# The first layer's attention output product in two halves of heads, with its transposes through a bank that is free

## The chip, the cores and the metric
The kernel runs on one NeuronCore of a Trainium2 chip. The metric is the device time in microseconds. The engines are TensorE (PE: matmuls and transposes; PEld: its weight loads), VectorE (DVE), ScalarE (ACT), GpSimd (POOL) and SyncE (SP, which issues the DMAs). They run side by side and wait for each other through semaphores only.

## What is computed
Two post-norm transformer layers on x of 4 batches x 512 tokens x 256 features, f32. Cut to the part that the change touches, the first layer:

```
x = layernorm(x + attention(x))      # 16 heads of 16, 4 key/value heads
x = layernorm(x + ffn(x))
# attention: encoded = softmax(q k^T) v, put together to 256 columns per token;
#            its result is encoded @ out_kernel
# ffn: _qdot rounds both operands to float8 e4m3:
ff_gate = _qdot(x, w_gating[0]); ff1 = _qdot(x, w_gating[1])
outputs = _qdot(gelu(ff_gate) * ff1, w_linear)
```

The second layer (a gated linear attention of 16 heads in 8 pairs, and a second feed-forward block) starts when the first is done for the first batch.

## The kernel before
A batch's 512 tokens are four chunks of 128; x and enc are kept with tokens on the partitions, and what a matmul contracts over must be turned, features on the partitions. PSUM is eight banks of 128 x 512 f32.

**Attention, layer one.** It runs in 16 units (4 batches x 4 key heads). A unit has eight steps: `scores` (L1417) into bank pairs 0-1 and 2-3, ScalarE's exponential `act_exp` (L499) of 128x1024 into `probs`, and for each pair of steps `encoded` (L1427) into bank 4 for even and bank 5 for odd units. VectorE's `take_enc` (L869) copies the unit's output, TensorE's `turn_enc` turns it in its own bank (L1435), VectorE's `normalise_enc` divides by the sums (L875, L878) into `enc`, 64 columns a unit. Two units fill one half (128 columns) of enc.

**End of a batch.** `turn_enc_t` (L1439) waits for all four units, turns both halves of enc into banks 6 and 7 (8 transposes, L1445); `act_enc_t` (L513, L515) copies both; `project_out0` (L1449, L1453) makes eight f32 products, each two records in the profile, into the same banks. VectorE adds x (`front_residual`, L884), and does statistics, variance, POOL's power (L251) and `normalise` (L258 to L274). `round_x` (L886) casts x to f8 (L889) and to bf16 (L893). SP turns the bf16 x with a DMA transpose (`turn_x_b16`, L327 to L331), and that is what `up0` (L1473) waits for.

**Feed-forward, layer one.** Its matmuls for batch f are spread by hand over the attention units of batch f+1: `up0` slices 0 to 7 (L1469) in banks 6 and 7, each rounded to bf16 by VectorE (L902). The gelus (L526) stand after the batch's last exponential on ScalarE, and need another table than the exponentials. VectorE's `multiply` (L907) and `round_hid` (`hid_magics` and `add_and_take`, L914 to L925) follow in the next batch's stream, and TensorE's `down0` after that. The order on VectorE around a batch's start is `enter_ffn0` (L936), on ScalarE the loop over units (L538), on TensorE the loop at L1602 on.

**After batch 3** there is no attention to hide in. TensorE turns layer two's first x (`turn_x`, L1502) and makes its first queries and keys (`first_queries_and_keys`, L1550) between the last unit's end and the product. The bf16 x is turned by TensorE there (`turn_last_x`, L1462) and copied by ScalarE (L519); up and down products of batches 3 and 2 alternate (`tail_up0`, `tail_down0`), with ScalarE rounding (L563) and taking the gelu of each slice. The weights of layer two are split into two f16 parts in between by `act_w1_high` (L510) and `w1_low` (L934).

Every order is written out by hand. Each engine executes its own list strictly in order, so a wait at the head of one stops all that is behind it. SP's list holds the loads of layer two's weight parts (`load_part`, L316), with the three DMA transposes of x between them.

Of the kernel before, what the change touches and what calls it, by code (L numbers as in the profile page):

```python
# [7 lines left out]
TOK = 128  # L8
# [17 lines left out]
def build_program(nc, a, out):  # L26
# [7 lines left out]
    with ctx:  # L34
# [47 lines left out]
        x_b16 = region_a[:, 15616:16128].bitcast(bf16)  # L82
        x_b16_c = x_b16.rearrange("p (k c n) -> p c k n", k=KT, c=NCH)
# [94 lines left out]
        def view_a(words, k=None):  # L178
# [23 lines left out]
            x_f8_ready x_b16_ready xb_turned xt_b16_loaded xt_b16_ready up0_done gate_up_rounded tail_rounded gelu_ready hid_ready  # L202
# [16 lines left out]
         x_f8_ready, x_b16_ready, xb_turned, xt_b16_loaded, xt_b16_ready, up0_done,  # L219
# [76 lines left out]
        def _(sp):  # L296
# [36 lines left out]
            def next_part(i):  # L333
                sp.wait_ge(w1_split, i - 1)
                load_part(i)

            next_part(2)
            turn_x_b16(0)
            next_part(3)
            turn_x_b16(1)  # L340
            next_part(4)
            next_part(5)
# [5 lines left out]
            turn_x_b16(2)  # L348
            for i in range(PAIRS - 2, PAIRS):
                next_part(i)  # L350
# [104 lines left out]
        def _(act):  # L455
# [61 lines left out]
            def act_xt_b16(bank):  # L517
                act.wait_ge(xb_turned, 1)
                nc.scalar.copy(xt_b16.rearrange("p k t -> p (k t)"), ps[:, bank, :].bitcast(bf16)).then_inc(xt_b16_ready, 1)  # L519
# [185 lines left out]
            act_xt_b16(4)  # L705
# [47 lines left out]
        def _(dve):  # L753
# [133 lines left out]
            def round_x(f):  # L887
# [3 lines left out]
                if f:  # L891
                    dve.wait_ge(xt_b16_loaded, f * 16)
# [1141 lines left out]
```

## Time and profile before
| | us |
|---|---|
| Median of 3 runs (lowest, highest) | 1138.2 (1137.06, 1142.48) |
| Profiled execution, its own time | 1146.02 |
| Its span | 1144.2 |
| TensorE busy | 1075.7 (94%) |
| VectorE busy | 858.8 (75%) |
| ScalarE busy | 608.6 (53%) |
| GpSimd busy | 104.7 (9%) |

The first layer takes roughly the first 290 us of the span, the second the rest. All times below are us from the start of the span. "Busy" leaves out waits; a row's idle time in square brackets is what the engine waited just before, with whom it waited for. The granted clock (PEclk) is 1.00 at 2.4 GHz and 0.50 at 1.2 GHz; a value between is a mean over a stretch that has both.

### The profile page before, as it was taken

The page shows a single profiled execution, that of the slowest core. Times are in us where ns is not written, and L with a number is a line of the kernel's source. Part 1 is how long each engine was busy: PE and PEld are TensorE (multiplying, and loading weights), DVE is VectorE, ACT ScalarE, POOL GpSimd, SP SyncE. Part 2 cuts the span into 40 slices and gives each one's busy share as a digit, 9 for nine tenths or more (in the row PEclk, how much of TensorE's full clock was granted, in tenths as well). Part 3 has the DMA queues.
Part 4 walks back from the last instruction along what each step waited for, and adds up shares of the span by engine and source line. Part 5 has one row for each costly group of instructions (what it writes and reads, how often), then busy time and mean ns, then how long its engine had stood idle before and what let it go on. Part 6 is the DMA issues. An engine that isn't in the chain of part 4 may idle for free.

```text
span 1144.2 us, 23535 instructions
## 1 busy us (share of the span) xinstructions
PE 1075.7 (94%) x8667; PEld 683.1 (60%) x8680; DVE 858.8 (75%) x1768; ACT 608.6 (53%) x1865; POOL 104.7 (9%) x67
## 2 busy tenths in 40 slices
PE   6788888896899999999999999999999999899998
PEld 4423233243566767766666867676866767666665
DVE  5985576777888888688888478888578888576445
ACT  4886787775555554155555155555245555333332
POOL 2100000000230100101010000101000102200001
PEclk8899998998999999999999999999999999999999
DMA  5221102020100001000001000000002002001111
GB/s 202 86 69 42 33 10 84 10 65 1 74 2 1 0 0 20 1 2 1 0 0 19 2 1 1 0 0 18 2 1 80 1 0 55 1 1 19 37 37 38
DMA packets 24786, 29.04 MB, mean 25 GB/s; under 512 B 19472, under 2 KB 20496, under 8 KB 23824
## 3 DMA queue, kind: packets, MB, share of 16 engines
q1 hardware_dynamic: 24720, 28.13, 7.8%
q8 instruction: 44, 0.72, 0.3%
q14 instruction: 22, 0.18, 0.1%
HBM read 21.05 MB, written 2.10 MB: 20 GB/s over the span
## 4 chain that ended last, share of the span: by engine, by line
PE 72%; DVE 16%; issue 4%; ACT 4%; DMA 1%; POOL 1%; DVEq 0%; POOLq 0%; ACTq 0%
PE ps L1533 12%; PE ps L1518 10%; PE ps L1812 7%; PE ps L1936 6%; PE ps L1774 5%; PE ps L1944 3%; PE ps L1757 3%; DVE region_b_sb L1124 3%; PE ps L1685 2%; PE ps L1427 2%; PE ps L1732 2%; PE ps L1673 2%; PE ps L1768 2%; PE ps L1469 2%; ACT region_b_sb L620 2%
## 5 line engine op out<-in xcount | busy, mean ns | idle before, releaser
L1533 PE MATMUL ps<-region_a_sb 128*128 (+1 forms) x768 | 186.5, 379 | 0.6 <-ACT region_b_sb L578 0.6
L499 ACT ACTIVATE region_b_sb<-ps 128x1024 f32<-128x1024 f32 x128 | 123.2, 1025 | 35.9 <-PE ps L1417 35.8
L1518 PE MATMUL ps<-region_a_sb 128*128 128x512 f16 x564 | 127.5, 379 | 1.6 <-DVE region_b_sb L1058 1.2
L584 ACT ACTIVATE region_b_sb<-ps 128x256 f32<-128x256 f32 x128 | 51.9, 405 | 130.9 <-PE ps L1533 130.9
L1533 PEld LDWEIGHTS ps<-region_a_sb 128*128 128x128 f16 x768 | 72.3, 98 | 69.4 <-issue 5.3
L1080 DVE RECIPROCAL region_b_sb<-region_b_sb 128x512 f32<-128x512 f32 x32 | 107.3, 3353 | 1.1
L415 POOL TENSOR_TENSOR region_b_sb<-region_b_sb,half_sb 128x8 f32<-128x8 f32 x32 | 52.4, 1636 | 546.0 <-DVE region_b_sb L1085 546.0
L609 ACT ACTIVATE region_a_sb<-ps 128x128 f32<-128x128 f32 x256 | 66.9, 282 | 47.8 <-PE ps L1774 47.8
L1518 PEld LDWEIGHTS ps<-region_a_sb 128*128 (+1 forms) x564 | 55.1, 98 | 61.2 <-DVE region_b_sb L1058 1.7
L620 ACT ACTIVATE region_b_sb<-ps,region_b_sb 128x64 f32<-128x64 f32 x256 | 77.8, 334 | 18.1 <-DVE region_b_sb L1155 16.0
L1812 PE MATMUL ps<-w_out_sb,region_b_sb 128*128 128x256 f16 x768 | 85.6, 273 | 0.0
L1936 PE MATMUL ps<-region_a_sb 128*128 128x512 f16 x384 | 83.7, 379 | 0.1
L1812 PEld LDWEIGHTS ps<-w_out_sb,region_b_sb 128*128 128x128 f16 x768 | 75.2, 98 | 10.2 <-issue 1.7
L1094 DVE SCALAR_TENSOR_TENSOR region_a_sb<-ps,region_b_sb 128x128 f32<-128x128 f32 x256 | 71.4, 344 | 7.9 <-POOL region_b_sb L415 7.0
L1427 PE MATMUL ps<-region_b_sb 128*32 128x512 f32 x512 | 69.7, 617 | 1.5 <-ACT region_b_sb L499 1.5
L1058 DVE SCALAR_TENSOR_TENSOR region_b_sb<-region_b_sb,ps 128x256 f32<-128x256 f32 x128 | 52.9, 414 | 17.1 <-ACT region_b_sb L585 17.1
L1936 PEld LDWEIGHTS ps<-region_a_sb 128*128 128x128 f16 x384 | 37.5, 98 | 44.9 <-DVE region_b_sb L1342 0.9
L1774 PE MATMUL ps<-region_b_sb 128*128 128x128 f32 x512 | 63.9, 279 | 0.0
L1774 PEld LDWEIGHTS ps<-region_b_sb 128*128 128x128 f32 x512 | 61.1, 195 | 0.9 <-DVE region_b_sb L1244 0.5
L740 ACT ACTIVATE region_b_sb<-ps,region_b_sb 128x512 f32<-128x512 f32 x32 | 22.0, 687 | 71.8 <-PE ps L1936 71.8
L1342 DVE SCALAR_TENSOR_TENSOR region_b_sb<-ps,region_b_sb 128x512 f32<-128x512 f32 x32 | 24.0, 751 | 46.2 <-PE ps L1936 44.1
L594 ACT CAST region_b_sb<-ps 128x1024 f32 (+1 forms) x32 | 34.0, 1062 | 46.2 <-PE ps L1673 46.2
(197 smaller groups left out, 2054.1 us busy)
## 6 DMA issues: line engine op xcount, KB each, us to landing
w_out_sb<-in_w_all SPq DMA_DIRECT2D x16, 448.0 KB, 4.0
region_b_sb<-in_x_t SPq DMA_DIRECT2D x4, 512.0 KB, 3.7
x_sb<-in_x SPq DMA_DIRECT2D x1, 2048.0 KB, 8.0
region_b_sb<-in_w_ff SPq DMA_DIRECT2D x2, 1024.0 KB, 8.5
region_b_sb<-in_w_out SPq DMA_DIRECT2D x1, 2048.0 KB, 8.0
region_a_sb<-in_w_ug SPq DMA_DIRECT2D x1, 2048.0 KB, 7.8
out_x<-x_sb SPq DMA_DIRECT2D x3, 512.0 KB, 2.6
w_out_sb<-in_w_ff SPq DMA_DIRECT2D x1, 1024.0 KB, 11.9
```

What stands on the lines that cost most here:

```text
L499: nc.scalar.activation(probs[:, s % 4], ps[:, 2 * (s % 2):2 * (s % 2) + 2, :], ACT.Exp).then_inc(exp_done, 1)
L609: last = nc.scalar.activation(og[:, c, h, :], ps[:, 6 + h, c * DV:(c + 1) * DV], ACT.Square, accum_out=ssq1[:, 2 * c + h:2 * c + h + 1])
L620: last = nc.scalar.activation(pv[:, w], ps[:, turned + 1, w], ACT.Exp, bias=top[:, g:g + 1], scale=-1.0, accum_out=total[:, g:g + 1])
L1058: nc.vector.scalar_tensor_tensor(gs[j][:, c, :], tanh_g[:, c % 2], 1.0, ps[:, c % 2, 256:512], ALU.add, ALU.mult).then_inc(gate_ready, 1)
L1080: nc.vector.reciprocal(cinv, csum).then_inc(cinv_ready, 1)
L1094: last = nc.vector.scalar_tensor_tensor(og[:, c, h, :], ps[:, 6 + h, c * DV:(c + 1) * DV], gain[:, g:g + 1], gs[j][:, c, h * DV:(h + 1) * DV],
L1427: last = nc.tensor.matmul(ps[32 * g:32 * g + 32, 4 + u % 2, :], v_all[:, b, k, sc, :], probs[:, 2 * (sc % 2) + g // 2, g % 2, :], start=(s ...
L1518: last = nc.tensor.matmul(ps[:, bank, :], columns_of(w, k, p, n * 128, 128), xp[:, k, :], start=(i == 0), stop=(i == len(products) - 1))
L1533: last = nc.tensor.matmul(ps[:, c % 2, :], xp[:, k, c * TOK:(c + 1) * TOK], columns_of(w, k, p, QKS, VG), start=(i == 0), stop=(i == len(p ...
L1774: last = nc.tensor.matmul(place(c, h), am[j][:, h, c, :], v1[j][:, c, h * DV:(h + 1) * DV], start=False, stop=(c == NCH - 1))
L1812: last = nc.tensor.matmul(ps[:, 4 + c // 2, (c % 2) * C:(c % 2 + 1) * C], o[:, h, c * TOK:(c + 1) * TOK], w_out1[:, w, h * C:(h + 1) * C], ...
L1936: last = nc.tensor.matmul(ps[:, 7 - 2 * (m % 2) - g, :], w[:, k, g * FF + m * 128:g * FF + (m + 1) * 128], xp[:, k, :], start=(i == 0), st ...
```

## The change
The product is made per half k of enc. The first half is turned (`turn_enc_t(b, 0)`) as soon as three units are normalised, ahead of the turn of the last unit; the second after it. Both go through bank 4. Each half has its own copy on ScalarE. Products of half 0 stand around the second turn. ScalarE's order around it is new: in batch 0 the next batch's first two exponentials stand between the two copies, in the others the copies stand between gelus. In the last batch the first queries and keys stand behind the product. `turn_x_b16` is TensorE's in every batch: it stands behind the fourth step pair of the next batch's first unit, into bank 6, and ScalarE copies after the second exponential of the second unit. SP's three DMA transposes are gone. In the last batch, VectorE's `enter_ffn0` has the residual, statistics and variance ahead of all roundings of the hidden layer but the first one's magic numbers. The bf16 x is stored in the order of x.

```diff
 # SP
-            def turn_x_b16(f):
-                sp.wait_ge(x_b16_ready, f + 1)
-                if f:
-                    sp.wait_ge(up0_done, f * FT)
-                sp.dma_start(xt_b16.rearrange("p k (c t) -> p (k c) t", t=TOK), x_b16, transpose=True).then_inc(xt_b16_loaded, 16)
...
 # ScalarE
-            def act_enc_t(f):
-                act.wait_ge(enc0_turned, f + 1)
-                nc.scalar.copy(enc_ts[f], ps[:, 6:8, :]).then_inc(enc0_t_ready, 1)
+            def act_enc_t(f, k):
+                act.wait_ge(enc0_turned, KT * f + k + 1)
+                nc.scalar.copy(enc_ts[f][:, k, :], ps[:, 4, :]).then_inc(enc0_t_ready, 1)
...
                 for s in range(PAIRSTEPS):
-                    if u or s >= 2:
+                    if u not in (0, KV) or s >= 2:
                         act_exp(u, s)
+                    if b and (k, s) == (1, 1):
+                        act_xt_b16(b - 1)
...
                 if k == KV - 1 and b == 0:
                     act_w1_high(0)
-                    act_enc_t(0)
+                    act_enc_t(0, 0)
+                    act_exp(KV, 0)
+                    act_exp(KV, 1)
+                    act_enc_t(0, 1)
                 elif k == KV - 1:
                     for m in range(FT):
-                        if b == BATCH - 1 and m == FT // 2 - 1:
+                        if m == (2 if b == BATCH - 1 else 3):
+                            act_enc_t(b, 0)
+                        if b == BATCH - 1 and m == 3:
                             act_turn_x(2)
-                        if m == FT // 2:
-                            act_enc_t(b)
+                        if m == 6:
+                            act_enc_t(b, 1)
...
 # VectorE, enter_ffn0
                 if f:
                     multiply(f - 1, 0)
                     multiply(f - 1, 1)
-                    round_hid(f - 1, 0)
+                    hid_magics(f - 1, 0)
+                    if not turn_x:
+                        add_and_take(f - 1, 0)
                     multiply(f - 1, 2)
                     multiply(f - 1, 3)
+                front_residual(f)
+                statistics()
+                variance()
+                if turn_x:
+                    add_and_take(f - 1, 0)
+                elif f:
+                    multiply(f - 1, 4)
+                    multiply(f - 1, 5)
+                normalise()
+                round_x(f)
                 if turn_x:
                     multiply(f - 1, 4)
                     multiply(f - 1, 5)
                     round_hid(f - 1, 1)
                     multiply(f - 1, 6)
                     multiply(f - 1, 7)
-                front_residual(f)
-                statistics()
-                variance()
-                if turn_x:
-                    hid_magics(f - 1, 2)
-                elif f:
-                    multiply(f - 1, 4)
-                    multiply(f - 1, 5)
-                normalise()
-                round_x(f)
-                if turn_x:
-                    add_and_take(f - 1, 2)
+                    round_hid(f - 1, 2)
                     round_hid(f - 1, 3)
...
 # TensorE
-            def turn_enc_t(f):
-                pe.wait_ge(enc_done, f * KV + KV)
-                if f:
-                    pe.wait_ge(gate_up_rounded, f * FT)
-                for k in range(KT):
-                    for c in range(NCH):
-                        last = nc.tensor.transpose(ps[:, 6 + k, c * TOK:(c + 1) * TOK], enc[:, c, k * 128:(k + 1) * 128],
-                                                   ident[:, :])
+            def turn_enc_t(f, k):
+                pe.wait_ge(enc_done, f * KV + KV - 1 + k)
+                for c in range(NCH):
+                    last = nc.tensor.transpose(ps[:, 4, c * TOK:(c + 1) * TOK], enc[:, c, k * 128:(k + 1) * 128], ident[:, :])
                 last.then_inc(enc0_turned, 1)
...
+            def project_out0(f, k, chunks):
+                pe.wait_ge(enc0_t_ready, KT * f + k + 1)
+                for c in chunks:
+                    last = nc.tensor.matmul(ps[:, 6 + c // 2, (c % 2) * C:(c % 2 + 1) * C],
+                                            enc_ts[f][:, k, c * TOK:(c + 1) * TOK], w_out0[:, k, :],
+                                            start=(k == 0 and c % 2 == 0), stop=(k == KT - 1 and c % 2 == 1))
...
+            def turn_x_b16(f, bank=6):
+                pe.wait_ge(x_b16_ready, f + 1)
                 for k in range(KT):
                     for c in range(NCH):
                         last = nc.tensor.transpose(ps[:, bank, :].bitcast(bf16)[:, k * T + c * TOK:k * T + (c + 1) * TOK],
-                                                   x_b16_c[:, c, k, :], identb[:, :])
+                                                   x_b16[:, c, k * 128:(k + 1) * 128], identb[:, :])
...
+                    if b and (k, sc) == (0, 3):
+                        turn_x_b16(b - 1)
...
                 if k == KV - 1:
+                    turn_enc_t(b, 0)
                     if b == BATCH - 1:
                         turn_x(2)
                     turn_enc(u)
-                    if b == 0:
+                    if b:
+                        pe.wait_ge(gate_up_rounded, b * FT)
+                    else:
                         pe.wait_ge(consts_loaded, 4 * 16)
                         pe.wait_ge(last_k_copied, 1)
+                    project_out0(b, 0, (0, 1))
+                    turn_enc_t(b, 1)
+                    project_out0(b, 0, (2, 3))
+                    project_out0(b, 1, range(NCH))
                     if b == BATCH - 1:
                         first_queries_and_keys(False)
-                    turn_enc_t(b)
-                    if b == BATCH - 1:
                         first_queries_and_keys(True)
-                    project_out0(b)
```

## Rows read from the trace of the kernel before

**Rows 1.** The page: shares of the span in the chain that ended last.
```profile
PE 72%; DVE 16%; issue 4%; ACT 4%; DMA 1%; POOL 1%; DVEq 0%; POOLq 0%; ACTq 0%
```

**Rows 2.** The chain, end of batch 0: start us, us, what.
```profile
92.55 1.08 PE ps L1445 x8
93.65 1.02 ACT region_a_sb L515
94.71 5.42 PE ps L1453 x16
...
107.50 3.20 DMA region_b_sb<-region_a_sb
```

**Rows 3.** Timeline, end of batch 0: start us, us, engine, line, operation, [idle before].
```profile
88.61 1.69 ACT L510 ACTIVATE region_a_sb<-w_out_sb 128x1792 f16<-128x1792 f32 x1
90.24 0.69 DVE L869 COPY region_b_sb<-ps 128x512 f32<-128x512 f32 x1 [0.75 <-PE ps L1427]
90.99 0.66 PE L1435 MATMUL ps<-ident_sb,region_b_sb 128*128 128x128 f32 x4 [0.81 <-DVE region_b_sb L869]
91.97 0.42 DVE L878 TENSOR_TENSOR region_b_sb<-ps,region_b_sb 128x256 f32<-128x256 f32 x1
...
100.23 1.22 DVE L884 TENSOR_TENSOR x_sb<-x_sb,ps 128x1024 f32<-128x1024 f32 x1 [5.89 <-PE ps L1453]
100.48 10.34 ACT L499 ACTIVATE region_b_sb<-ps 128x1024 f32<-128x1024 f32 x11 [3.98 <-PE ps L1417]
...
106.54 1.07 PE L1427 MATMUL ps<-region_b_sb 128*32 128x512 f32 x8
106.78 0.69 DVE L893 CAST region_a_sb<-region_a_sb 128x1024 bf16<-128x1024 fp8e4 x1
```

**Rows 4.** Windows: from:to, us; PE, PEld, DVE, ACT, POOL busy (records); PEclk, DMA, GB/s.
```profile
90.20:94.71 4.51, 1.72 (x12) 1.28 (x13) 3.31 (x4) 1.16 (x3) 0.00 (x0) 1.00 0.02 5
94.71:100.05 5.34, 5.34 (x16) 4.10 (x17) 0.00 (x0) 1.79 (x2) 0.00 (x0) 0.68 0.54 173
...
196.30:202.31 6.01, 6.01 (x16) 4.63 (x17) 1.08 (x3) 5.25 (x7) 0.00 (x0) 0.60 0.00 0
253.42:257.14 3.72, 3.72 (x16) 2.95 (x16) 3.62 (x9) 3.72 (x6) 0.00 (x0) 1.00 0.02 4
255.05:258.59 3.54, 3.10 (x15) 2.01 (x14) 3.44 (x10) 3.54 (x5) 0.00 (x0) 1.00 0.00 0
259.00:266.00 7.00, 0.04 (x2) 0.01 (x1) 6.35 (x20) 0.59 (x1) 1.12 (x1) 0.75 0.00 1
```

**Rows 5.** Timeline of ScalarE, end of batch 1.
```profile
141.90 1.01 ACT L515 COPY region_a_sb<-ps 128x1024 f32<-128x1024 f32 x1 [2.34 <-PE ps L1445]
...
145.01 1.28 ACT L499 ACT_TABLE_LOAD   x1
...
148.73 10.34 ACT L499 ACTIVATE region_b_sb<-ps 128x1024 f32<-128x1024 f32 x11 [0.49 <-PE ps L1417]
```

**Rows 6.** Timeline, end of batch 2 and its first up product.
```profile
195.23 1.01 ACT L515 COPY region_a_sb<-ps 128x1024 f32<-128x1024 f32 x1 [2.78 <-PE ps L1445]
...
202.75 10.35 ACT L499 ACTIVATE region_b_sb<-ps 128x1024 f32<-128x1024 f32 x11 [1.17 <-PE ps L1417]
...
214.90 1.49 PE L1469 MATMUL ps<-region_b_sb 128*128 128x512 bf16 x3 [2.87 <-DMA region_b_sb<-region_a_sb]
```

**Rows 7.** Timeline, end of batch 3.
```profile
247.34 1.09 PE L1502 MATMUL ps<-ident_sb,xs_sb 128*128 128x128 f32 x8
...
249.54 1.90 PE L1550 MATMUL ps<-region_a_sb 128*128 128x512 f16 x8
...
258.59 1.22 DVE L884 TENSOR_TENSOR x_sb<-x_sb,ps 128x1024 f32<-128x1024 f32 x1
...
266.00 1.03 PE L1462 MATMUL ps<-identb_sb,region_a_sb 128*128 128x128 bf16 x8 [6.96 <-DVE region_a_sb L893]
...
267.07 1.01 ACT L519 COPY region_b_sb<-ps 128x1024 bf16<-128x1024 bf16 x1 [7.48 <-PE ps L1462]
```

More of the change, by code:

```diff
@@ L81, in build_program @@
         x_f8 = region_a[:, 15360:15616].bitcast(f8)
-        x_b16 = region_a[:, 15616:16128].bitcast(bf16)
-        x_b16_c = x_b16.rearrange("p (k c n) -> p c k n", k=KT, c=NCH)
+        x_b16 = region_a[:, 15616:16128].bitcast(bf16).rearrange("p (c n) -> p c n", c=NCH)
         w_lin0 = view(FT * C // 2).bitcast(bf16).rearrange("p (k n) -> p k n", k=FT)
@@ L326, in _ @@
             load_part(1)
-            def turn_x_b16(f):
-                sp.wait_ge(x_b16_ready, f + 1)
-                if f:
-                    sp.wait_ge(up0_done, f * FT)
-                sp.dma_start(xt_b16.rearrange("p k (c t) -> p (k c) t", t=TOK), x_b16, transpose=True).then_inc(xt_b16_loaded, 16)
-            def next_part(i):
+            for i in range(2, PAIRS - 2):
                 sp.wait_ge(w1_split, i - 1)
                 load_part(i)
[L337 to L342, printed above, removed]
             sp.dma_start(gnorm[:, :], a["gnorm"]).then_inc(wo_loaded, 16)
@@ L890, in round_x @@
                 dve.wait_ge(x_f8_ready, f + 1)
-                if f:
-                    dve.wait_ge(xt_b16_loaded, f * 16)
-                nc.vector.tensor_copy(x_b16_c, x_f8.rearrange("p (c k n) -> p c k n", c=NCH, k=KT)).then_inc(x_b16_ready, 1)
+                nc.vector.tensor_copy(x_b16.rearrange("p c n -> p (c n)"), x_f8).then_inc(x_b16_ready, 1)
             def tail_residual(f):
@@ L1437, in turn_enc @@
                 last.then_inc(enc_turned, 1)
-            def turn_enc_t(f):
-                pe.wait_ge(enc_done, f * KV + KV)
-                if f:
-                    pe.wait_ge(gate_up_rounded, f * FT)
-                for k in range(KT):
-                    for c in range(NCH):
-                        last = nc.tensor.transpose(ps[:, 6 + k, c * TOK:(c + 1) * TOK], enc[:, c, k * 128:(k + 1) * 128],
-                                                   ident[:, :])
-                last.then_inc(enc0_turned, 1)
-            def project_out0(f):
-                pe.wait_ge(enc0_t_ready, f + 1)
-                for c in range(NCH):
-                    for k in range(KT):
-                        last = nc.tensor.matmul(ps[:, 6 + c // 2, (c % 2) * C:(c % 2 + 1) * C],
-                                                enc_ts[f][:, k, c * TOK:(c + 1) * TOK], w_out0[:, k, :],
-                                                start=(k == 0), stop=(k == KT - 1))
-                last.then_inc(out0_done, 1)
-            def turn_last_x(bank):
-                pe.wait_ge(x_b16_ready, BATCH)
+            def turn_enc_t(f, k):
+                pe.wait_ge(enc_done, f * KV + KV - 1 + k)
+                for c in range(NCH):
+                    last = nc.tensor.transpose(ps[:, 4, c * TOK:(c + 1) * TOK], enc[:, c, k * 128:(k + 1) * 128], ident[:, :])
+                last.then_inc(enc0_turned, 1)
+            def project_out0(f, k, chunks):
[4 more added lines that the diff above has]
+                                            start=(k == 0 and c % 2 == 0), stop=(k == KT - 1 and c % 2 == 1))
+                if k == KT - 1:
+                    last.then_inc(out0_done, 1)
+            def turn_x_b16(f, bank=6):
+                pe.wait_ge(x_b16_ready, f + 1)
                 for k in range(KT):
@@ L1900, in _ @@
             first[2]()
-            turn_last_x(4)
-            pe.wait_ge(xt_b16_ready, 1)
+            turn_x_b16(BATCH - 1, 4)
+            pe.wait_ge(xt_b16_ready, BATCH)
             tail_up0(0)
```

18 lines of the change are left out of this document (8 added, 10 removed).

## The prediction
> **What bounds the kernel now.** I read the chain of waits first, for the shares [rows 1]: TensorE 72%, VectorE 16%. The change touches only the first layer, so I then read the chain and the timeline around the end of each batch's attention. The reader is to see a string of short steps that wait for each other at the end of batch 0: VectorE copies the unit's output, TensorE turns it, VectorE divides (done at 91.97 + 0.42 = 92.39) [rows 3], TensorE turns all of enc (1.08), ScalarE copies 1.02, and only then do the 16 product matmuls run, 5.42 us [rows 2]. VectorE's residual starts at 100.23, ScalarE's exponentials resume at 100.48, the rounded x is ready at 107.47 [rows 3], and its DMA transpose takes until 107.50 + 3.20 = 110.70 [rows 2]. Then I looked at the granted clock [rows 4]: 0.68 during the product of batch 0 and 0.60 in batch 2 (5.34 and 6.01 us), 1.00 in batch 3, where the same 16 matmuls take 3.72 us. Ahead of the slow one TensorE was busy 1.72 of 4.51 us; ahead of the quick one stand dense query and key matmuls [rows 7]. So the product costs 232 ns a record at the 2.4 GHz level and up to 1.7 us (batch 0) and 2.3 us (batch 2) more where the clock has dropped to 1.2 GHz for part of it.
>
> **The change, batch 0.** Time is counted from the end of unit 3's last product at 90.18 (VectorE's copy starts at 90.24 [rows 3]).
> Now: copy 0.69, turn 0.66, divide 0.7, turn 1.08, ScalarE copy 1.02, product 5.42, with the gaps between them 9.9 us.
> After: the first half is turned at once into bank 4 (4 transposes, half of 1.08, 0.55), under VectorE's copy. ScalarE ends its weight rounding at 90.30 [rows 3], copies the half (half of 1.02 and some for the start, 0.6 by estimate; between 0.5 and 1.02) by 91.5. The unit's turn still ends at 91.65. Two calls of the product (4 records, 0.93) cover the division until 92.6; second turn 0.55 to 93.15; two more calls 0.93 to 94.1 cover ScalarE's second copy (to 93.95: it sits behind two exponentials of 0.94, from 10.34 for 11 [rows 3], work that it did anyway); four calls 1.86 end at 95.95. TensorE is almost never idle in these 5.8 us, so I take 232 ns a record. The product ends 4.1 us earlier. With the clock low as now (338 ns) it would be 2.4 us. I take 4.1: the nearest row is batch 3's, whose product follows dense work.
> Scores, exponentials and the residual all move by that 4.1 us.
>
> **x turned by TensorE.** x_b16 is ready at 107.47, unit 4's last product ends at 107.61 [rows 3]: both move together, so TensorE's 8 transposes (1.03 [rows 7]) start without a wait. Queued behind them are the next scores, and behind those the exponentials. ScalarE's copy of x (1.01 [rows 7]) stands after the second exponential of the unit, waits some 0.65 us for the turn, and so the next exponential comes 1.7 us late. But before, TensorE waited for the DMA: x ready 107.47, first up product after 110.70 [rows 2], say 110.8. After: second exponential done at 100.48 + 8 × 0.94 = 108.0 less 4.1 = 103.9, turn until 104.6, copy until 105.6, exponential 106.5, scores, up product at 106.95, against 110.8 less 4.1 = 106.7. The change from DMA to TensorE costs 0.2 us there; its bounds are a gain of 1.3 (nothing of it on the path) and a loss of 1.7 (all of the delay). Batch 0 gives 3.9. SP's queue only loses three transposes; the loads behind them come no later.
> The Trainium skill ("TensorE: Matmul & The Clock Gate", Part 4, PE-mode transpose) measures about 275 ns for one such transpose in a kernel, so by it, taken one after another, 8 would be an estimated 2.2 us and the three batches would give 3.5 us less. The row has 8 in 1.03 us, since they overlap, and I go by the row.
>
> **Batch 1.** ScalarE becomes the bound. It is idle 2.34 us before its enc copy at 141.90, then has four tanh-gelus (some 0.55 each, between the copy's end and 145.01), a table load of 1.28 and two exponentials, and is idle 0.49 again before the one at 148.73 [rows 5]. After, the two copies (1.2 for 1.01) are interleaved with the gelus, and of the idle 2.34 about 0.3 is left (the second half turn ends at 141.5, worked out as in batch 0): 2.34 − 0.3 − 0.2 = 1.9, and the 0.49 behind late scores goes but for 0.1. Gain 2.3. The product ends 4.1 earlier, but 2 us of it waits for ScalarE. Less 0.2 for x: 2.1.
>
> **Batch 2.** The same, with a longer slow product (6.01 [rows 4]) that goes to 3.72. ScalarE is idle 2.78 before its copy and 1.17 before the exponential at 202.75 [rows 6]: 2.78 + 1.17 − 0.5 − 0.2 = 3.3, so that one starts at 199.45. Here the DMA transpose came late: the first up product ran at 214.90, after 2.87 us of idle, and its records shown took 1.49, up to 216.39 [rows 6]. Without the DMA it starts at 106.95 − 96.4 (the exponential after the product in batch 0) = 10.55 after 199.45, at 210.0, and ends at 211.0. VectorE's rounding of it follows at once and bounds the next 10 us. Gain 5.4.
>
> **Batch 3.** The product ends at 257.14 [rows 4], VectorE's residual starts at 258.59 [rows 7], late by its own roundings. After: the turn of layer two's x (1.09), which starts as the unit's last product ends (247.34 [rows 7]), stands behind the first half turn (0.55); 247.34 + 0.55 + 1.09 + 0.66 = 249.7 is the end of the unit's turn; then calls 0.93, turn 0.55, calls 0.93, a wait of 0.3 for ScalarE's gelus, calls 1.86: done about 254.3. VectorE reaches it in time, since most of the 3.44 us that it was busy ahead of it [rows 4] comes later now, and so does an add-and-take (1.4 by estimate). The residual at 254.3, statistics, variance, POOL's power (filled by the 1.4), normalise and two casts take 7.4 (258.59 to 266.00 [rows 7]) and end at 261.8 against 265.9: 4.1 earlier. The roundings pushed behind are then done at about 270.1, some 0.4 later than now; the down products need them one by one from 268 on. ScalarE's pace of the tail (a rounding and a gelu per slice) then moves as a whole by 4.1. The query and key matmuls (1.90 [rows 7] and half as many again) move behind the product and end at 257.3; ScalarE is then in its weight roundings, as now. TensorE's idle 7 us before turning x [rows 4] shrinks to 3, with the clock probably still falling; bounds for that are 0 and 1.4 more. I take 0.
>
> **Sum.** 3.9 + 2.1 + 5.4 + 4.1 = 15.5 us. Against it stand new holes of TensorE in batches 1 and 2: product done about 1.2 us before the first exponential after the table load, and 0.5 after it. A drop of the clock there would make attention, paced by ScalarE (0.94 per exponential, two per scores and product), TensorE's instead: product and scores, 1.67 for two exponentials of 1.88, would take up to twice that (estimate). I put 1.4 us in all on it. 15.5 − 1.4 = 14.1. The span of the profile is 1144.2 and its time 1146.0; the same run would be 1132. The median of the runs is 1138.2, and the second layer, 850 us of the span, is untouched, so 1138.2 − 14.1 = 1124.1.
>
> **The rivals.**
> 1. The clock falls all the same, in the products or after them. For: ahead of the product of batch 3 now stand 12 transposes and waits (some 2.2 us), where before the matmuls were dense up to it; and the holes above. Against: in batch 0 the gaps are filled. Then batch 0 gives 2.4, batch 1 2.1 − 1.4, batch 2 4.4 − 1.4, batch 3 4.1 − 1.4: 8.8, so 1129.4.
> 2. ScalarE's delay by the copy of x (1.7 us a batch, three batches) isn't absorbed. For: exponentials run back to back, 10.34 us for 11 [rows 3]. Against: from the first up product on, ScalarE waits for TensorE. 15.5 − 3 × 1.5 = 11, less 1.4: 1128.6.
> 3. The last batch's gain is lost where layer two begins, by a load or by roundings now later. For: VectorE's roundings end 0.4 later than now. Against: the load of layer two's weights follows the last down product and moves with it. 14.1 − 4.1 = 10.0: 1128.2.
> 4. Slower. TensorE's turn of x stands in order in the attention stream; today SP waits for x and TensorE goes on. If VectorE's chain to x_b16 comes late by W in each of three batches, scores and exponentials stop for W. It is even with today at W = 14.1/3 = 4.7 us and slower by 0.5% from W = 6.6. At W = 8 it is 1138.2 − 14.1 + 24 = 1148. Against: the chain is 7.2 us from residual to x [rows 3], and its order on VectorE in batches 0 to 2 is the same.
> 5. No gain that can be measured: ScalarE's work, 3 us more of copies, sets the whole first layer. 1136. Against: its idle of 2.34 and of about 4 us in the ends of the batches.
>
> **How the numbers follow.** Forecast 0.55, rival 1 0.17, rival 2 0.10, rival 3 0.08, rival 5 0.06, rival 4 0.04. The likeliest gives 1124.1. Range 1118 to 1133: the low end takes a held clock in the tail (1.4), no holes (1.4) and the x edit at its better bound (1.5 in two batches); the high end holds rivals 1 to 3 with some to spare. About 0.5% (5.7 us) is what a measurement can tell from no change: faster 0.90, same 0.06, slower 0.04.
>
> **What would show it.** The profile after should have: the 16 product records of batches 0 to 2 at a granted clock of 1.00, spread over some 4.3 us and ending about 5.8 us after the unit's last product; no DMA transpose from region_a into region_b; 8 transposes before the second unit's scores without a long wait for VectorE; ScalarE idle for under 0.5 us between the gelus; residual of batch 3 4 us sooner after the last product; the stretch from batch 0's end to layer two's first pair 14 to 16 us shorter. I am wrong if TensorE waits over 1 us for x_b16, or if the clock drops within the attention units.

## The result: 11 us faster, 3 us less than forecast

| | before | after |
|---|---|---|
| Median, us (lowest, highest), of all runs | 1140.34 (1137.06, 1142.8) of 4 | 1129.23 (1128.99, 1129.68) of 4 |
| Ratio, 95% interval | | 0.9901 (0.9878 to 0.9924) |
| Profiled execution, its own time | 1146.02 | 1128.99 |
| Its span | 1144.2 | 1126.9 |
| TensorE / VectorE / ScalarE busy | 1075.7 / 858.8 / 608.6 | 1066.5 / 858.7 / 611.6 |

The forecast was 1124.1 (1118 to 1133). The medians differ by 11.1 us where 14.1 were forecast (the interval of the ratio is 8.7 to 13.9 us), and the two profiled executions by 17.0. That these two disagree by 6 us is the first thing to explain: after's profiled execution lies at its median, before's lies above all the four runs of this table.

The page of after: busy time and share, the chain's shares (they answer to [rows 1]), and the granted clock in 40 slices.

```profile
PE 1066.5 (95%) x8691; PEld 674.1 (60%) x8704; DVE 858.7 (76%) x1768; ACT 611.6 (54%) x1872; POOL 105.1 (9%) x67
...
PEclk9899999999999999999999999999999999999999
...
PE 71%; DVE 16%; ACT 6%; issue 5%; POOL 0%; DVEq 0%; ACTq 0%; POOLq 0%
```

The shares hardly moved; 17 us are 1.5% of the span. To see where they went, the first layer has to be cut at places that both kernels have. I use the start of VectorE's copy of each batch's last unit output (called the mark below) and, for the end, VectorE's clearing of layer two's state. These rows of after mark batch 0's start, batch 1's, batch 2's, batch 3's and layer two's (start us, us, engine, line, operation):

```profile
89.53 0.69 DVE L862 COPY region_b_sb<-ps 128x512 f32<-128x512 f32 x1 [0.76 <-PE ps L1419]
...
133.19 0.69 DVE L862 COPY region_b_sb<-ps 128x512 f32<-128x512 f32 x1 [0.34 <-PE ps L1419]
...
184.76 0.68 DVE L862 COPY region_b_sb<-ps 128x512 f32<-128x512 f32 x1
...
236.30 0.68 DVE L862 COPY region_b_sb<-ps 128x512 f32<-128x512 f32 x1
...
271.64 0.38 DVE L1250 MEMSET region_b_sb<- 128x384 f32 x1
```

So stage b0 is 133.19 − 89.53 = 43.66 us, and so on. The same for every kernel that was run:

| kernel | profiled execution | b0 | b1 | b2 | b3 |
|---|---|---|---|---|---|
| before, the profile shown | 1146.0 | 48.31 | 52.97 | 56.57 | 40.28 |
| before again (e1) | 1139.0 | 48.35 | 51.43 | 51.43 | 40.00 |
| x by TensorE only (e3) | 1142.5 | 48.00 | 52.80 | 53.84 | 40.04 |
| order of the last residual only (e4) | 1142.6 | 46.58 | 51.44 | 56.45 | 39.76 |
| before, gaps filled (e7) | 1136.5 | 46.61 | 51.44 | 51.43 | 39.48 |
| halves only (e2) | 1132.1 | 44.01 | 50.73 | 50.69 | 39.62 |
| after, old order of roundings (e6) | 1133.5 | 43.67 | 50.27 | 50.27 | 40.37 |
| **after, the profile shown** | 1129.0 | 43.66 | 51.57 | 51.54 | 35.34 |
| after again (e9) | 1130.1 | 43.66 | 50.27 | 50.25 | 36.36 |
| after, x by DMA (e5) | 1127.0 | 43.97 | 50.75 | 50.73 | 35.65 |
| after, gaps filled (e8) | 1127.2 | 43.66 | 50.28 | 50.26 | 35.35 |
| after, batch ends filled (e10) | 1127.5 | 43.66 | 50.27 | 50.26 | 36.19 |
| after, x by DMA, ends filled (e11) | 1125.7 | 44.01 | 49.52 | 49.52 | 35.34 |
| e10 with one more copy (e12) | 1128.8 | 44.15 | 50.77 | 50.74 | 35.69 |

Profile against profile the gain is 0.7 (before the first mark) + 4.65 + 1.40 + 5.03 + 4.94 + 0.6 (layer two) = 17.3, the difference of the spans. Against the second profile of the same kernel before it is 4.69 − 0.14 − 0.11 + 4.66 and 1.2 outside the stages = 10.3. Batches 1 and 2 give nothing there, and 1.2 us each in the second profile of after (50.27 and 50.25). The stretch ahead of the first mark differs by 1.75 us between the two profiles of after (89.53 and 91.28), so the stages are a sharper measure than whole spans.

**Batch 0's end**, timeline of after; it answers to [rows 3].

```profile
90.28 0.66 PE L1427 MATMUL ps<-ident_sb,region_b_sb 128*128 128x128 f32 x4 [0.23 <-DVE region_b_sb L862]
90.57 1.95 ACT L485 ACTIVATE region_b_sb<-ps 128x1024 f32<-128x1024 f32 x2
90.82 1.10 PE L1440 MATMUL ps<-region_b_sb,region_a_sb 128*128 128x256 f32 x4
...
91.76 0.65 PE L1434 MATMUL ps<-ident_sb,region_b_sb 128*128 128x128 f32 x4
92.24 2.83 PE L1440 MATMUL ps<-region_b_sb,region_a_sb 128*128 128x256 f32 x12
...
95.18 1.22 DVE L877 TENSOR_TENSOR x_sb<-x_sb,ps 128x1024 f32<-128x1024 f32 x1 [1.56 <-PE ps L1440]
95.44 7.51 ACT L485 ACTIVATE region_b_sb<-ps 128x1024 f32<-128x1024 f32 x8 [2.41 <-PE ps L1409]
```

The product's first four records stand between the turns, the second turn follows at 91.76, and the other twelve run to 95.07. From the mark to the residual it was 100.23 − 90.24 = 9.99 us [rows 3] and is 5.65. The window from 89.40 to 95.08 (columns as in [rows 4]) shows the clock at its 2.4 GHz level throughout, with TensorE busy 5.45 of 5.68 us, where it was 0.68 during the product [rows 4]:

```profile
89.40:95.08 5.68, 5.45 (x34) 4.09 (x32) 3.31 (x4) 3.13 (x5) 0.00 (x0) 1.00 0.11 22
```

**Batch 3's end.** The residual starts 242.39 − 236.30 = 6.09 us after the mark, against 258.59 − 248.09 = 10.50 in the timeline of before [rows 7], and TensorE waits 3.39 us for the rounded x, not 6.96:

```profile
242.39 1.22 DVE L877 TENSOR_TENSOR x_sb<-x_sb,ps 128x1024 f32<-128x1024 f32 x1 [0.56 <-PE ps L1440]
...
250.06 0.62 PE L1450 MATMUL ps<-identb_sb,region_a_sb 128*128 128x128 bf16 x8 [3.39 <-DVE region_a_sb L884]
```

### The profile page after: what moved, and what is told of

Read it like the earlier page. It is cut to its first block, busy times and chain, and to the rows that moved or that the text cites. A ratio compares the mean times of both kernels' runs of the same rounds, so it can differ in the third digit from the quotient of the medians.

```text
span 1126.9 us, 23580 instructions
## 1 busy us (share of the span) xinstructions
PE 1066.5 (95%) x8691; PEld 674.1 (60%) x8704; DVE 858.7 (76%) x1768; ACT 611.6 (54%) x1872; POOL 105.1 (9%) x67
## 4 chain that ended last, share of the span: by engine, by line
PE 71%; DVE 16%; ACT 6%; issue 5%; POOL 0%; DVEq 0%; ACTq 0%; POOLq 0%
PE ps L1519 11%; PE ps L1504 10%; PE ps L1804 7%; PE ps L1928 6%; PE ps L1766 5%; PE ps L1936 3%; PE ps L1419 3%; PE ps L1749 3%; DVE region_b_sb L1116 3%; PE ps L1677 2%; ACT region_b_sb L613 2%; PE ps L1409 2%; PE ps L1724 2%; PE ps L1665 2%; ACT region_b_sb L485 2%
## 5 line engine op out<-in xcount | busy, mean ns | idle before, releaser
L1804 PEld LDWEIGHTS ps<-w_out_sb,region_b_sb 128*128 128x128 f16 x768 | 75.1, 98 | 10.3 <-issue 1.7
L1409 PE MATMUL ps<-region_a_sb 64*128 64x512 f16 x256 | 47.1, 396 | 14.9 <-ACT region_b_sb L485 14.6
```

What stands on the lines that cost most here:

```text
L1409: last = nc.tensor.matmul(ps[:, 2 * (s % 2) + z, :], kt0[m, b, k, sc * TOK:(sc + 1) * TOK], q4t[m, b, 2 * k + j, :], start=True, stop=True)
L1804: last = nc.tensor.matmul(ps[:, 4 + c // 2, (c % 2) * C:(c % 2 + 1) * C], o[:, h, c * TOK:(c + 1) * TOK], w_out1[:, w, h * C:(h + 1) * C], ...
```

## The experiments

### e1: the kernel before, unchanged

> The kernel before, unchanged. Theory: the profiled execution on which the prediction rests (1146.0 us) had more time at the low granted clock than the usual run (1140.3), so a second profile shows the same rows but fewer low stretches in the first 320 us, and a time of 1137 to 1143. Rival: the low stretches are the same ones in every execution, then the second profile has 15 us times share lost to the clock as the first, and the 5.7 us between the executions lie elsewhere (in the second layer). Ratio to before 1.000.

Measured: 1138.82 (1137.99 to 1142.37), ratio to before 0.9991 (0.9977 to 1.0005). The products of batches 0, 1 and 2 in its timeline of TensorE:

```profile
94.53 5.41 PE L1453 MATMUL ps<-region_b_sb,region_a_sb 128*128 128x256 f32 x16 [1.10 <-ACT region_a_sb L515]
...
142.82 3.72 PE L1453 MATMUL ps<-region_b_sb,region_a_sb 128*128 128x256 f32 x16 [1.10 <-ACT region_a_sb L515]
...
194.25 3.72 PE L1453 MATMUL ps<-region_b_sb,region_a_sb 128*128 128x256 f32 x16 [1.10 <-ACT region_a_sb L515]
```

Only batch 0's is slow; the other two take the 3.72 us of the 2.4 GHz level. In the profile that the prediction was made from all three were slow (5.42, 5.41 and 6.01). So that profile was of an unlucky execution: the same program, 7.0 us longer, 6.7 of them in stages b1 and b2 (1.54 and 5.14). It is a rare one: of the 60 timed runs of this kernel that accompany the experiments, three took 1145.6 or more, and their median is 1139.5. Batch 0's slow product isn't in every execution either (e4's profile, with the same orders there, has 3.72 in batches 0 and 1).

### e7: the kernel before with its gaps filled

Ten matmuls whose output nobody reads are added to the end of each of batches 0 to 2, into the free bank 4.

```diff
+            def filler(b, n):
+                pe.wait_ge(enc_done, b * KV + KV - 1)
+                for _ in range(n):
+                    nc.tensor.matmul(ps[:, 4, :], kt0[:, b, 0, 0:TOK], q4t[:, b, 0, :], start=True, stop=True)
...
+                    if b < BATCH - 1:
+                        filler(b, 3)
                     turn_enc(u)
+                    if b < BATCH - 1:
+                        filler(b, 3)
...
+                    if b < BATCH - 1:
+                        filler(b, 4)
                     project_out0(b)
```

> The kernel before with ten matmuls more in each of batches 0 to 2 that nothing reads, in TensorE's idle time ahead of the unit's turn (3), the turn of enc (3) and the product (4), 215 ns each. Theory: the granted clock stays at 1.00 in all three products, each of 3.7 us, and the stage lengths are 46.6, 51.4 and 51.4 in every execution: about 1137.2, with a spread of under 1.5 us; it is the clock's share of the whole change, some 2 us of 11 in the median. If the clock is most of the gain, 1131 or less. If the added matmuls delay the chain, over 1139.

Measured: 1136.81 (1135.86 to 1138.04), ratio 0.9968 (0.9955 to 0.9982), so 3.6 us (interval 2.0 to 5.1) for work that computes nothing. Batch 0's product in its timeline, with two of the three groups of fillers:

```profile
90.40 0.82 PE L1442 MATMUL ps<-region_a_sb 128*128 128x512 f16 x3
...
93.74 1.03 PE L1442 MATMUL ps<-region_a_sb 128*128 128x512 f16 x4
95.01 3.72 PE L1458 MATMUL ps<-region_b_sb,region_a_sb 128*128 128x256 f32 x16 [0.24 <-ACT region_a_sb L515]
```

3.72 us in place of 5.41, at the same place in the same chain; batches 1 and 2 have 3.72 as well. Its twelve runs lie within 2.2 us, where the 20 of the kernel before beside them spread over 8.7 (1136.95 to 1145.64). This splits batch 0's gain: 48.35 − 46.61 = 1.74 us is the clock, 46.61 − 44.01 = 2.60 the shorter chain (e2's stage has the halves alone), and 44.01 − 43.66 = 0.35 the turn of x.

### e2, e3, e4: each part alone

e2 is before with the product in halves, the new order on TensorE and ScalarE, and nothing else:

```diff
+                    turn_enc_t(b, 0)
...
                     turn_enc(u)
...
+                    project_out0(b, 0, (0, 1))
+                    turn_enc_t(b, 1)
+                    project_out0(b, 0, (2, 3))
+                    project_out0(b, 1, range(NCH))
...
-                    turn_enc_t(b)
...
-                    project_out0(b)
```

> Only the product in two halves of heads (with ScalarE's new order and the first queries and keys behind it); x is still turned by DMA and the last roundings stand ahead of the residual. My steps give it 4.1 + 2.3 + 3.3 in batches 0 to 2, about 1 in batch 3, where the residual waits for VectorE: some 10 us of the profile's 17, in the profile against the profile, and about 7 between medians. If the gain is the clock's alone, the product records are at full clock and the rest is unchanged, and it is 1.7 + 1.7 + 2.3 = 5.7.

Measured: 1131.91 (1130.99 to 1133.23), ratio 0.9932 (0.9918 to 0.9947): 7.6 us of gain. In the stages, against e1: 4.3 in b0, 0.7 in b1 and b2 each, 0.4 in b3. In b1 and b2 of its profile the clock is low behind the product, which costs 1.2 each (50.73 and 50.69 against 49.52 in e11, below).

e3 is before with x turned by TensorE in every batch:

```diff
+                    if b and (k, s) == (1, 1):
+                        act_xt_b16(b - 1)
...
+                    if b and (k, sc) == (0, 3):
+                        turn_x_b16(b - 1)
...
-            turn_x_b16(0)
-            next_part(3)
-            turn_x_b16(1)
```

> Only x turned by TensorE in every batch. My steps give 0.2 us lost in each of batches 0 and 1, and some 2 gained in batch 2 where the DMA transpose came late: 1 to 2 us faster at most, 1 slower if the late DMA is rare. Rival (ScalarE's copy is not absorbed): 1.7 us a batch, 5 us slower.

Measured: 1142.42 (1139.99 to 1143.68), ratio 1.0018 (1.0006 to 1.0030): 2 us slower (0.7 to 3.4), between the loss of 1 that was expected if the late DMA is rare and the rival's 5. Its profile has the low clock in all three products. Its stages are no longer than those of the profile of before that has that too (48.00, 52.80, 53.84 against 48.31, 52.97, 56.57), so in its profile the turn itself costs nothing; but there TensorE had waited for the DMA, and in e1, where the products of batches 1 and 2 are quick, it doesn't (rows under batch 1 below). How much of the 2 us is the turn in such executions, and how much are slow products in more of them, is open: no profile of e3 in such an execution was taken.

e4 is before with VectorE's new order in the last batch:

```diff
-                    round_hid(f - 1, 0)
+                    hid_magics(f - 1, 0)
...
+                front_residual(f)
+                statistics()
+                variance()
+                if turn_x:
+                    add_and_take(f - 1, 0)
...
-                front_residual(f)
-                statistics()
-                variance()
```

> Only VectorE's order in the last batch: residual, statistics and normalise ahead of the roundings. Now the residual starts 1.45 us after the product ends, and the rounding work between normalise and the turn is unchanged, so 1.3 us faster. Rival (all of the deferred roundings were on the path): 3.4 us or more.

Measured: 1141.95 (1137.87 to 1145.74), ratio 1.0010 (0.9995 to 1.0025): nothing. In its timeline VectorE comes to the residual early and then waits for the product:

```profile
254.22 1.22 DVE L884 TENSOR_TENSOR x_sb<-x_sb,ps 128x1024 f32<-128x1024 f32 x1 [3.55 <-PE ps L1454]
```

### e6: the whole change, but VectorE's old order in the last batch

```diff
-                    hid_magics(f - 1, 0)
-                    if not turn_x:
-                        add_and_take(f - 1, 0)
+                    round_hid(f - 1, 0)
...
+                if turn_x:
+                    multiply(f - 1, 4)
+                    multiply(f - 1, 5)
+                    round_hid(f - 1, 1)
+                    multiply(f - 1, 6)
+                    multiply(f - 1, 7)
                 front_residual(f)
                 statistics()
                 variance()
```

> The kernel after, but VectorE's order of the last batch as before (roundings 0 and 1 ahead of the residual). Theory: the order is worth nothing alone, where the product ends late (measured 1.001), but with the halves the product ends 3 us earlier and VectorE would be late: stage 3 of the halves alone is 39.6 us against 35.3 in the kernel after. So 4.3 us slower than the kernel after: 1133.5. Rival: the 4.3 us come from elsewhere (x, clock), then 1129 to 1130.

Measured: 1133.65 (1133.01 to 1135.6), ratio 0.9942 (0.9922 to 0.9961), as forecast. VectorE's timeline at the end of batch 3:

```profile
244.79 0.75 DVE L898 TENSOR_TENSOR region_b_sb<-region_b_sb 128x512 bf16<-128x512 bf16 x2
245.46 1.22 DVE L877 TENSOR_TENSOR x_sb<-x_sb,ps 128x1024 f32<-128x1024 f32 x1
```

The residual follows a rounding with no wait. From the mark to the residual the four kernels have: before 10.50, halves alone 10.49, order alone 9.09, both 6.09 us. With the halves alone VectorE is late, with the order alone TensorE is; stage b3 falls by 0.4 with the first, 0.2 with the second (both against e1's 40.00), and by 3.6 to 4.7 with both (36.36 in e9, 35.34 in the profile of after). Some 3 to 4 us of this belong to neither part alone.

### e5: the whole change, but x turned by the DMA as before

```diff
+            def turn_x_b16(f):
+                sp.wait_ge(x_b16_ready, f + 1)
...
+                sp.dma_start(xt_b16.rearrange("p k (c t) -> p (k c) t", t=TOK), x_b16, transpose=True).then_inc(xt_b16_loaded, 16)
...
-                    if b and (k, sc) == (0, 3):
-                        turn_x_b16(b - 1)
```

> The kernel after, but x of batches 0 to 2 turned by DMA transposes again. Theory from the stage lengths: with the halves alone, batches 1 and 2 are 0.85 us shorter each than in the kernel after, and batch 0 is 0.35 longer, so the turn by TensorE costs 1.3 us and this kernel is at about 1128 (1129.2 with the kernel after). Rival, as forecast: 0.2 us a batch lost against an early DMA, more won against a late one, so 1129 to 1131.

Measured: 1128.52 (1126.93 to 1129.8), ratio 0.9897 (0.9874 to 0.9920), against 0.9901 (0.9878 to 0.9924) for the change. The third part of the change adds nothing.

### e8, e9, e10: does the clock fall in the new holes?

A hole is a stretch in which TensorE waits. In the profile of after the clock is low behind three of them; these windows are of batches 1 and 3 (columns as in [rows 4]), and the third stretch, 193.0 to 197.0, lies in batch 2:

```profile
134.48:138.73 4.25, 4.25 (x22) 3.15 (x20) 3.92 (x10) 4.04 (x7) 0.00 (x0) 1.00 0.00 0
138.73:142.66 3.93, 2.02 (x14) 0.35 (x14) 3.82 (x14) 3.92 (x5) 0.33 (x1) 0.91 0.00 0
142.66:145.48 2.82, 2.82 (x18) 0.41 (x14) 2.22 (x6) 2.09 (x3) 0.78 (x1) 0.51 0.00 0
...
252.19:255.35 3.16, 3.16 (x12) 1.39 (x12) 3.02 (x8) 1.25 (x2) 0.00 (x0) 0.61 0.01 3
```

The product of batch 1 runs at 1.00; then ScalarE's gelus and its table load keep TensorE half idle, and in the 2.82 us that follow it is busy all the time at 0.51, the 1.2 GHz level. In the timeline of after, that is eight attention matmuls in 1.92 us, which take 1.07 at the full clock:

```profile
137.75 1.28 ACT L485 ACT_TABLE_LOAD   x1
...
140.12 0.39 PE L1409 MATMUL ps<-region_a_sb 64*128 64x512 f16 x2 [1.39 <-ACT region_b_sb L485]
...
143.62 1.92 PE L1419 MATMUL ps<-region_b_sb 128*32 128x512 f32 x8
```

e8 is after with five unread matmuls behind the product of batches 1 and 2 and twenty around the turn of the last x; e10 has only the first of these; e9 is after unchanged.

```diff
                     project_out0(b, 1, range(NCH))
+                    if b in (1, 2):
+                        filler(b, 5)
...
             first[2]()
+            filler_tail(14)
             turn_x_b16(BATCH - 1, 4)
+            filler_tail(6)
```

> The kernel after with matmuls that nothing reads in TensorE's remaining holes: 5 behind the product in batches 1 and 2 (during ScalarE's table load), 14 ahead of the last turn of x and 6 behind it. Theory: the low stretches at 142, 193 and 252 us go; batches 1 and 2 give up to 1 us each, the tail 1.4: 1126. Rival: ScalarE and VectorE set those stages, the clock there is free: 1129.

> The kernel after, unchanged, as the reference for the other runs of this call: 1128.5 to 1129.7.

> The kernel after with the 5 unread matmuls behind the product in batches 1 and 2 only, and none in the tail. The stage of batch 3 was 35.34 us with the low clock and 35.35 without, so the tail's fill was worth nothing and this is as fast as with all of them: 1127.1. If the tail's fill gives something between executions, 1127.5 to 1128.5.

Measured: e8 1127.06 (1126.84 to 1127.81), ratio 0.9884 (0.9862 to 0.9906); e9 1129.44 (1128.88 to 1130.07), 0.9908 (0.9884 to 0.9931); e10 1128.13 (1127.48 to 1128.82), 0.9899 (0.9873 to 0.9924). Between e9 and e10 the five matmuls give 1.3 us in the medians; the intervals of the ratios overlap, though the slowest run of e10 (1128.82) is below the quickest of e9 (1128.88). In the stages: 51.57 and 51.54 where the clock fell in the holes, 50.25 to 50.28 in the profiles of e6, e8, e9 and e10, where it didn't, so 1.3 us each. In e9's profile it happened not to fall there; it was low for longer in the tail (250.0 to 257.0, where after has 251.0 to 255.0; the stage is 36.36 against 35.34) and once more at the start of layer two (297.5 to 301.5). In the same program the clock thus falls at different places in different executions, and a median takes in all of them. What the tail's fillers are worth lies between nothing and 1.0 us (after 35.34, e8 35.35, e10 36.19, e9 36.36), depending on the execution.

### e11 and e12: what the turn of x costs once the gaps are filled

e11 is e5 with e10's fillers. e12 is e10 with a second, smaller copy on ScalarE that nobody reads:

```diff
+                if f < BATCH - 1:
+                    nc.scalar.copy(scratch[:, :], ps[:, bank, :].bitcast(bf16)[:, 0:T], saturate=False)
                 nc.scalar.copy(xt_b16.rearrange("p k t -> p (k t)"), ps[:, bank, :].bitcast(bf16)).then_inc(xt_b16_ready, 1)
```

> The same fills, with x of batches 0 to 2 turned by DMA. It prices the turn by TensorE and ScalarE at a clock that is full on both sides. As forecast (0.2 us a batch): stages of 44.0, 50.1 and 50.1 us against 43.7, 50.3, 50.3, so 1127. Rival, read from the stages at the low clock (0.85 us in batches 1 and 2 each): 44.0, 49.4 and 49.4, 1125.7. In some executions the third transpose lands 1.5 us late, which costs up to 1.5 more.

> The fills, and ScalarE makes half of its copy of x once more into a tile that nothing reads (about 0.6 us in each of batches 0 to 2). Theory: the copy is on the path there, since the next exponential, its scores and the first up product wait behind it, so each stage is 0.6 longer and the time 1.8 us more: 1128.9. Rival (ScalarE has slack behind the first up product, the forecast's reason for 0.2): under 0.5 us in all.

Measured: e11 1125.41 (1124.74 to 1126.86), ratio 0.9873 (0.9847 to 0.9900), the fastest of all; against e10 0.35 us longer in b0 and 0.75 shorter in b1 and in b2, as the rival in its expectation had it. e12 1129.89 (1128.0 to 1131.24), ratio 0.9913 (0.9889 to 0.9938): 0.59 us more of ScalarE per batch makes the three stages 0.49, 0.50 and 0.48 longer. ScalarE's copy of x stands almost whole on the path.

The timelines of batch 1 show why. First e10, then e11:

```profile
145.21 0.69 DVE L884 CAST region_a_sb<-region_a_sb 128x1024 bf16<-128x1024 fp8e4 x1
...
147.52 0.62 PE L1454 MATMUL ps<-identb_sb,region_a_sb 128*128 128x128 bf16 x8
...
148.18 1.01 ACT L505 COPY region_b_sb<-ps 128x1024 bf16<-128x1024 bf16 x1
...
150.49 1.04 PE L1461 MATMUL ps<-region_b_sb 128*128 128x512 bf16 x4
```

```profile
146.55 0.70 DVE L898 CAST region_a_sb<-region_a_sb 128x1024 bf16<-128x1024 fp8e4 x1
147.27 1.24 SPq L331 DMA_TRANSPOSE region_b_sb<-region_a_sb  x1
...
151.09 1.04 PE L1475 MATMUL ps<-region_b_sb 128*128 128x512 bf16 x4
```

In e10 x is ready at 145.90 and the first up product runs at 150.49: 4.6 us, of which a DMA of 3.1 would have needed two thirds. In e11 x is ready at 147.25 and 3.84 us pass, with no wait on the DMA shown. Where the products are quick, the DMA is hidden in batches 1 and 2, in the kernel before too (e1's row under batch 1 below); only in batch 0 TensorE's turn is the quicker way.

## Why the prediction held in direction and missed in size

**Batch 0: forecast 3.9, measured 4.65 to 4.69.** The mechanism was right. The product ends at 95.07, 5.6 us after the unit's last product (89.46), for a forecast 5.8, and its clock is 1.00. From the mark to the residual 4.34 us are gone, for a forecast 4.1. The x edit, a loss of 0.2 in the sum, is a gain of 0.35 (e10 against e11). Two readings were off: the eight turns take 0.62 us, and the 1.03 of [rows 7] had been read at a low clock (the window of 259 to 266 ahead of them has 0.75 [rows 4], that of the eight turns 0.50); and before's first up product ran at 111.05, 0.35 us behind the end of the DMA, not at "say 110.8". The two rows of after, then the one of before:

```profile
102.49 0.62 PE L1450 MATMUL ps<-identb_sb,region_a_sb 128*128 128x128 bf16 x8
103.15 1.01 ACT L505 COPY region_b_sb<-ps 128x1024 bf16<-128x1024 bf16 x1 [0.20 <-PE ps L1450]
```

```profile
111.05 0.81 PE L1469 MATMUL ps<-region_b_sb 128*128 128x512 bf16 x3 [1.29 <-DMA region_b_sb<-region_a_sb]
```

The Trainium skill ("TensorE: Matmul & The Clock Gate", Part 4, PE-mode transpose) has about 275 ns for one such transpose, an estimated 2.2 us for eight in a row. By that figure, batch 0 would have lost by this edit where it gained; the measured 0.62 us decides, 78 ns each: a record is 219 ns long, and the eight overlap.

**Batch 1: forecast 2.1 (2.3 for ScalarE, less 0.2 for x), measured 1.40 between the profiles and −0.14 against the usual execution.** The residual does start earlier: 5.79 us after the mark (138.98 − 133.19), against 9.86 in the profile of before (148.41 − 138.55) and 8.17 in e1 (146.58 − 138.41). But ScalarE bounds this stage, as the text said. Its term of 1.9 for the idle ahead of the enc copy is what is left where nothing spoils it: e11, with the old x and the ends filled, has 49.52 against 51.43 in e1, 1.91 us.

The rest is three terms, read from the stages. First, before's profile had 52.97 − 51.43 = 1.54 us more than e1, which the slow product costs: 0.49 in late scores, which the text counted as 0.4, and a wait of 1.17 for the DMA ahead of the first up product, which it didn't count and which e1 doesn't have. Before, then e1:

```profile
159.18 0.81 PE L1469 MATMUL ps<-region_b_sb 128*128 128x512 bf16 x3 [1.17 <-DMA region_b_sb<-region_a_sb]
```

```profile
157.51 0.81 PE L1469 MATMUL ps<-region_b_sb 128*128 128x512 bf16 x3 [0.16 <-issue]
```

Second, the turn of x by TensorE and ScalarE costs 0.75 (e10 against e11), not 0.2. Third, the clock behind the product costs 1.30 where it falls. Profile against profile that is 1.91 + 1.54 − 0.75 − 1.30 = 1.40. The step that failed is "Less 0.2 for x": it took batch 0's wait for the DMA and held it for every batch, and in batches 1 and 2 of the usual execution there is none that the turn could save.

**Batch 2: forecast 5.4, measured 5.03 between the profiles and −0.11 against the usual execution.** In the same terms it is 1.91 + 5.14 − 0.74 − 1.28 = 5.03. The 5.14, the slow product and the late DMA, were things of that one execution and are what made this batch larger than batch 1. In it one of the three DMA transposes landed late (issue to landing, before, then e1):

```profile
DMA to landing us min/median/max: 3.1/3.2/4.8
```

```profile
DMA to landing us min/median/max: 3.1/3.1/3.2
```

One more profile had such a late one (e4, 4.6; stage b2 56.45), and e2, e5, e7 and e11 had none over 3.2. Both executions also had the slow product in batch 2 (6.01 [rows 4], 6.09 in e4). What makes the DMA late, and whether the two go together, is open.

**Batch 3: forecast 4.1, measured 4.66 to 4.94** (3.6 to 3.9 in e9's execution, where the clock was low for longer in the tail). The path was as described: the residual 4.41 us sooner after the mark, and 3.39 us of idle before the turn for a forecast 3. The text names the order as the reason that VectorE is in time, but prices the two edits as one, which is right for the sum; the expectation for e4 split it and gave the order alone 1.3 us, and that missed.

**Holes: forecast −1.4 in all, found, and mis-sized.** It is 1.3 for each of batches 1 and 2 in which the clock falls, so 2.6 in the profile of after and nothing in e9's. The prediction's last sentence said it would be wrong if the clock dropped within the attention units. It does, in batches 1 and 2 of the profile of after: not in the products, but in the first units behind them.

**The sum: the step that cost most.** "1138.2 − 14.1 = 1124.1" subtracts from the median a gain that was counted in one profiled execution, and that execution was 7.8 us above the median. Nearly all of this excess lay in batches 1 and 2, which is where 7.5 of the forecast 15.5 us came from. Counted in the profiles, 17.0 us came for the 14.1 forecast; counted between medians, 11.1. The sign that the text named for it, 14 to 16 us less from batch 0's end to layer two, is 16.0 between the two profiles (198.1 and 182.1) and 9.1 against e1 (191.2). The text put the two numbers side by side and took their difference for a constant offset that both kernels share.

**The rivals.** By their times alone the first three (1129.4, 1128.6, 1128.2) lie nearer to the measured 1129.2 than the forecast does; the stages have to decide. The first (the clock falls anyway) is partly true: not in the products of any profile of the changed kernel, but in the holes. That its time fits to 0.2 us is luck: it had 2.4 for batch 0, which gave 4.7. The second (ScalarE's copy isn't absorbed) is true in part: 0.5 us of a copy of 0.59 lengthen the stage (e12), and the turn costs 0.75 in batches 1 and 2, half of the 1.5 that it named, and nothing in batch 0. The third (the last batch's gain lost at layer two) is not: b3 keeps 4.7, and the rest of the span moves by 0.6. The fourth would need TensorE to wait for x; the turns of x of batches 0 to 2 (102.49, 149.22 and 200.77 in the timeline of after) show no wait for VectorE. The fifth is excluded by the measured ratio.

What the 11.1 us consist of, as far as the runs separate it: about 3.6 is the clock in the products, which ten unread matmuls per batch give as well (e7, 2.0 to 5.1); about 4 more is the shorter chain of the halves (e2, 7.6 together); the 3.5 that remain are the last batch, for which the order on VectorE and the halves are both needed (without the order, e6, its stage is 4.0 to 5.0 longer); the turn of x by TensorE is within 1 us of nothing (e5), and costs 1.1 net in b0 to b2 where the gaps are filled (e11 against e10). Their medians differ by 2.7; 0.85 more is stage b3, in which e10's profile has the low clock for longer, and the rest isn't separated. The shares are differences between medians, each good to 1 or 2 us.

## What to carry to other kernels

Take a second profile of the same program before a gain is counted in the first: what an edit removes must be a wait that is there in most executions, and the sum is to be made against a profile whose own time lies at the median. Where an engine's order is changed to take one operation sooner, look for the other engine that comes just behind it: here, in the last batch, each of two edits alone gave 0.4 us or less and the two together 3.6 to 4.7 us. Before a hidden DMA is replaced by work of TensorE and ScalarE, read its slack in each batch by itself, in a usual execution and after the rest of the change.

## What the runs showed of the hardware

- The granted clock falls at different places in different executions of one program. The same 16 records took 3.72, 5.41 or 6.01 us (batch 2 of e1, batch 0 of e1, [rows 4]), and the same kernel's profiled executions took 1146.0 and 1139.0 us. The kernel after had low stretches in batches 1, 2 and the tail in one profile, and in the tail and at 297.5 in the other.
- Unread matmuls in TensorE's gaps can pay for themselves: 3.6 us in the kernel before (e7), 1.3 by medians in the changed one (e10 against e9). With x left to the DMA as well, e11 is 4.0 us below e9 (1125.41 and 1129.44).
- Eight bf16 transposes of 128x128 in a row take 0.62 us at the 2.4 GHz level and 1.03 where the clock was low [rows 7]; one record is 219 ns long in the first case and 314 in the second, so the eight overlap in both.
- Cutting a PSUM copy of ScalarE in two costs 0.17 us: 0.59 + 0.59 for halves of 128x512, 1.01 for the whole [rows 5].
- A DMA transpose of 128x1024 bf16 within SBUF lands in 3.1 to 3.2 us, and one of three in 4.6 to 4.8 in two of seven kernels' profiles.
